# Early feed-forward tile and weight units, a reordered end of attention, and the last batch's value sums normalised on ScalarE

## The diff under test

- x1's first tile of batch 0 is loaded, and its statistics and normalised rows are made, during the last attention window; the second block begins with its transposes. The tiles xt and xn are shared by both blocks.
- The first three weight units are loaded, cast (ScalarE) and split (VectorE) in pieces of 128x512 in the last window, into early_hi and early_lo.
- At the end the first tile's transposes run ahead of the last pair's product, and the second tile's transposes after two of the projections.
- In the last batch the value sums are multiplied with the reciprocals on ScalarE, in four pieces a half head, instead of one GpSimd operation.

```diff
@@ sync, window
+                else:
+                    sp.dma_start(xt[0][:], dram["x1"][NT]).then_inc(x_in[0], 16)
...
+                    if last and h % 4 == 0 and h // 4 < N_EARLY:
+                        if h:
+                            sp.wait_ge(early_lo_done, h)
+                        sp.dma_start(early_stage, dram["w"][N_ATT_UNITS + UNIT_ORDER[h // 4]]).then_inc(early_in, 16)
@@ tensor, end of attention
-            for r in range(8 - LAG, 8):
-                use_pair(NB - 1, H - 1, r)
-
-            for u in range(NT):
+            def tail_rows(u, places):
+
                 pe.wait_ge(o_ready, NB * 2 * H - 1 + u)
                 for fc in range(KC):
-                    if u or fc >= 2:
-                        pe.wait_ge(r_lo, R_END + KC * u + fc - 1)
-                    transpose_chunk(s_exp[fc % 2][:], lambda g: o_rows[:, TG * u + g, :], fc).then_inc(tp_full, 1)
-                pe.wait_ge(r_lo, R_END + KC * (u + 1))
-                for g in range(TG):
-                    if u:
-                        pe.wait_ge(wk_free, g + 1)
-                    if u == 0 and g == 0:
-                        pe.wait_ge(gate_in, NB * 32)
-                    projection(work(g), TG * u + g, range(KC)).then_inc(wk_full, 1)
+                    if fc >= len(places):
+                        pe.wait_ge(r_lo, R_END + KC * u + fc - len(places) + 1)
+                    transpose_chunk(places[fc % len(places)], lambda g: o_rows[:, TG * u + g, :], fc).then_inc(tp_full, 1)
+
+            def tail_projection(n):
+                if n >= TG:
+                    pe.wait_ge(wk_free, n - TG + 1)
+                pe.wait_ge(r_lo, R_END + KC * (n // TG + 1))
+                projection(work(n % TG), n, range(KC)).then_inc(wk_full, 1)
+
+            for r in range(8 - LAG, 7):
+                use_pair(NB - 1, H - 1, r)
+            tail_rows(0, [work(g) for g in range(TG)])
+            use_pair(NB - 1, H - 1, 7)
+            pe.wait_ge(gate_in, NB * 32)
+            for n in range(2):
+                tail_projection(n)
+            tail_rows(1, [s_exp[g][:] for g in range(2)])
+            for n in range(2, GPB):
+                tail_projection(n)
@@ scalar
+                    dst = t["xn"] if b == NB else xt[u]
+                    nc.scalar.activation(dst[:, g, :], xt[u][:, g, :], ACT.Identity, scale=rstd[:, u, g:g + 1],
                                          bias=shift[:, u, g:g + 1]).then_inc(x_ready, 1)
+
+            def normalise_rows(b, h, half):
+
+                n = b * (2 * H) + 2 * h + half
+                if h % KC == 0:
+                    act.wait_ge(bg_full, bg_at[b, ("o", half, h // KC)] + 1)
+                act.wait_ge(o_ready, n)
+                act.wait_ge(sum_done, n + 2)
+                act.wait_ge(inv_done, n + 2)
+                for g in range(TG):
+                    ins = nc.scalar.activation(o_rows[:, TG * half + g, h * HD:(h + 1) * HD], o_sum[half][:, g, :],
+                                               ACT.Identity, scale=inv_l[half][:, g:g + 1])
+                ins.then_inc(o_ready, 1)
@@ scalar, window, behind the two exponentials of a step
+                        if last and r == 4 and h:
+                            normalise_rows(b, h - 1, 1)
+                        if last and r == 7:
+                            normalise_rows(b, h, 0)
+                        if (3, 4) <= (h, r) < ((4, 0) if last else (4, 4)):
                             normalise_x(b + 1, h - 3, [r % TG])
+                        if last and h % 4 == 1 and h // 4 < N_EARLY and r % 2 == 0:
+                            k, i = h // 4, r // 2
+                            act.wait_ge(early_in, 16 * (k + 1))
+                            nc.scalar.copy(early_piece(t["early_hi"], k, i),
+                                           early_stage[:, i * D:(i + 1) * D]).then_inc(early_hi_done, 1)
@@ gpsimd, window
-                        if h in (2, 3) and r == 1 and not last:
+                        if h in ((2,) if last else (2, 3)) and r == 1:
                             inverse_deviation(b + 1, h - 2)
-                        if r == 4 and (h or b):
+                        if r == 4 and (h or b) and (h == 0 or not last):
                             normalise(b if h else b - 1, (h - 1) % H, 1)
-                        if r == 7:
+                        if r == 7 and not last:
                             normalise(b, h, 0)
...
-            normalise(NB - 1, H - 1, 1)
@@ vector, window and end
+                        if last and h % 4 == 2 and h // 4 < N_EARLY and r % 2 == 1:
+                            k, i = h // 4, r // 2
+                            dve.wait_ge(early_hi_done, 4 * k + i + 1)
+                            nc.vector.tensor_tensor(early_piece(t["early_lo"], k, i), early_stage[:, i * D:(i + 1) * D],
+                                                    early_piece(t["early_hi"], k, i), ALU.subtract).then_inc(early_lo_done, 1)
-                        if not last and h in (1, 2) and r in (2, 3, 6, 7):
+                        if h in ((1,) if last else (1, 2)) and r in (2, 3, 6, 7):
                             statistics(b + 1, h - 1, [(2, 3, 6, 7).index(r)])
...
+            low_part(NB - 1, H - 1, 7)
+            tail_low(0)
+            take_pv(NB - 1, H - 1, 1)
+            for n in range(2):
+                tail_gated(n)
+            tail_low(1)
+            for n in range(2, GPB):
+                tail_gated(n)
@@ feed-forward
-    stage_of = ["gates", "tile"] + ["xn", "gates"] * 5 + ["gates"] * 4
+    stage_of = [None] * N_EARLY + ["gates", "xn"] * 4 + ["gates"] * 5
-    unit_at = {(0, m): m + 1 for m in range(1, 11)}
+    unit_at = {(0, m): m + 1 for m in range(2, 11)}
@@ feed-forward, sync
-            sp.dma_start(xt[0][:], dram["x1"][NT]).then_inc(x_in[0], 16)
-            for n in range(2):
-                load_unit(n)
+            load_unit(N_EARLY)
             sp.dma_start(gate[0], dram["gates"][1, 0:1].rearrange("b k n -> (b k n)").partition_broadcast(P)).then_inc(gate_in[0], 16)
-            load_unit(2)
-            sp.wait_ge(w_lo, 2)
             sp.dma_start(xt[1][:], dram["x1"][NT + 1]).then_inc(x_in[1], 16)
@@ feed-forward, vector
-            statistics(0, 0, range(TG))
-            normalise(0, 0)
-            low_of_unit(0)
             for fc in range(KC):
                 split_norm(0, 0, fc)
-            low_of_unit(1)
             batch(0)
```

More of the change, by code:

```diff
@@ L60 @@
 ]
+UNIT_ORDER = [s[k] + i for s in SITES for i in range(s["chunks"] // KC) for k in ("up", "down")]
+N_EARLY = 3
 C_ADA = 0
@@ L89, in sem @@
         return ctx.enter_context(nc.semaphore(name))
-    wa_hi = sb("wa_hi", [P, N_ATT_UNITS, KC, D], F16)
-    wa_lo = sb("wa_lo", [P, N_ATT_UNITS, KC, D], BF16)
-    xt = [sb(f"xt{u}", [P, TG, D], F32) for u in range(NT)]
+    wp_hi = sb("wp_hi", [P, KC, D], F16)
+    wp_lo = sb("wp_lo", [P, KC, D], BF16)
+    wa_hi = [t["early_hi"][:, u] for u in range(U_PROJ)] + [wp_hi[:]]
+    wa_lo = [t["early_lo"][:, u] for u in range(U_PROJ)] + [wp_lo[:]]
+    xt = t["xt"]
     xr4 = sb("xr", [P, KC, D], F32)
     xr = [xr4[:, i] for i in range(4)]
-    ada_stage = sb("ada_stage", [P, KC, D], F32)
+    ada_stage = t["xn"]
     stats = sb("stats", [P, NT, TG, 6], F32)
@@ L148, in attention, with early_piece @@
     bias_parts = [gate[0:NB, 0:D // 2].bitcast(BF16), gate[0:NB, D // 2:D].bitcast(BF16), bias3[:]]
+    early_stage = xt[1][:].rearrange("p g n -> p (g n)")
+    def early_piece(parts, k, i):
+        return parts[:, k].rearrange("p k n -> p (k n)")[:, i * D:(i + 1) * D]
     def work(i):
@@ L256, in attention @@
     k_rows = sem("k_rows")
+    early_in = sem("early_in")
+    early_hi_done = sem("early_hi_done")
+    early_lo_done = sem("early_lo_done")
     tp_full = sem("tp_full")
@@ L450, in cols_product @@
                     for k, (a, w) in enumerate(SPLIT):
-                        mm = nc.tensor.matmul(out, wa[w][:, U_QKV + c // KC, kc, c % KC * P:(c % KC + 1) * P],
+                        mm = nc.tensor.matmul(out, wa[w][U_QKV + c // KC][:, kc, c % KC * P:(c % KC + 1) * P],
                                               hh[a][u][:, kc, :], start=(kc == 0 and k == 0),
@@ L460, in rows_product @@
                     for k, (a, w) in enumerate(SPLIT):
-                        mm = nc.tensor.matmul(out, hh[a][u][:, kc, g * P:(g + 1) * P], wa[w][:, unit, kc, cols],
+                        mm = nc.tensor.matmul(out, hh[a][u][:, kc, g * P:(g + 1) * P], wa[w][unit][:, kc, cols],
                                               start=(kc == 0 and k == 0), stop=(kc == KC - 1 and k == 2))
@@ L471, in projection @@
                     for k, (a, w) in enumerate(SPLIT):
-                        mm = nc.tensor.matmul(out, hh[a][u][:, kc, g * P:(g + 1) * P], wa[w][:, U_PROJ, kc, :],
+                        mm = nc.tensor.matmul(out, hh[a][u][:, kc, g * P:(g + 1) * P], wa[w][U_PROJ][:, kc, :],
```

(79 more changed lines are left out.)

1 line of the change is left out of this document (removed).

## The program it belongs to

```python
h = layernorm(x, g1, be1) * (1.0 + scale_msa) + shift_msa
h = attention(h, Wqkv, bqkv, Wproj, bproj)      # softmax(q k^T / sqrt(32)) v, projected
x = x + gate_msa * h
h = layernorm(x, g2, be2) * (1.0 + scale_mlp) + shift_mlp
x = x + gate_mlp * (gelu(h @ W1 + b1) @ W2 + b2)
...
norm = where(mask, _layernorm(x) * (1.0 + scale) + shift, 0.0)
ssm_out = where(mask, gelu(norm @ ssm_w1 + ssm_b1) @ ssm_w2 + ssm_b2
                    + gelu(norm @ bwd_w1 + bwd_b1) @ bwd_w2 + bwd_b2, 0.0)
x = x + gate_msa * ssm_out
x = x + gate_mlp * (gelu_tanh((_layernorm(x) * (1.0 + scale_mlp) + shift_mlp) @ ff_w1 + ff_b1) @ ff_w2 + ff_b2)
```

## Baseline

| | |
|---|---|
| median of 3 runs | 2731.85 us (2727.21 to 2735.07) |
| the profiled execution's own time | 2723.52 us |
| its span | 2721.7 us |
| granted TensorE clock, mean | 0.981 |
| busy: PE, PEld | 2572.5 us (95%), 1303.9 us (48%) |
| busy: VectorE (DVE), ScalarE (ACT), GpSimd (POOL) | 1697.8 (62%), 993.5 (37%), 1193.5 us (44%) |
| DVE cast of a chunk (L1421), mean of 256 | 481 ns |
| DVE low part of a chunk (L1423), mean of 256 | 770 ns |

### Its profile

One profiled execution on the slowest core, in us unless ns is written; L12 is line 12 of the kernel. 1 busy time (PEld: TensorE's weight loads), 2 busy tenths in 40 slices (PEclk: granted clock), 3 DMA queues, 4 the chain that ended last, 5 costly groups with the idle time before them and its releaser, 6 DMA issues.

```text
span 2721.7 us, 47279 instructions
## 1 busy us (share of the span) xinstructions
PE 2572.5 (95%) x19228; PEld 1303.9 (48%) x19228; DVE 1697.8 (62%) x2466; ACT 993.5 (37%) x1722; POOL 1193.5 (44%) x791
## 2 busy tenths in 40 slices
PE   8788999999999998987699999999999999999997
PEld 3334565555555554444244444444444444444443
DVE  4378778887788778784573655436554365533654
ACT  4236556565556556554331121112211122111221
POOL 1057778987899779997201210002100021000310
PEclk9799999999999999998799999999999999999999
DMA  3131002210221102111431001000010000100001
GB/s 142 55 128 58 20 24 83 71 25 21 73 72 33 25 19 58 48 44 38 179 124 62 9 8 70 1 1 9 9 71 1 1 9 8 71 1 1 9 8 70
DMA packets 47479, 119.45 MB, mean 44 GB/s; under 512 B 10031, under 2 KB 10183, under 8 KB 41854
## 3 DMA queue, kind: packets, MB, share of 16 engines
q1 hardware_dynamic: 46238, 116.26, 13.2%
q10 hardware_dynamic: 1024, 0.13, 0.0%
HBM read 72.04 MB, written 18.96 MB: 33 GB/s over the span
## 4 chain that ended last, share of the span: by engine, by line
PE 50%; DVE 1%; DMA 0%; issue 0%; POOL 0%; DVEq 0%; POOLq 0%
PE hid L1288 24%; PE acc L1303 24%; PE tp L1268 2%; DMA fx<-x_dram 0%; DVE fh_lo L1423 0%; DVE fh_hi L1421 0%; DVE fgated L1476 0%; DVE fstats L1444 0%; DVE wf_lo L1432 0%; DVE xn L1459 0%; POOL frstd L1389 0%; DVE fx L1479 0%; DVE fmv L1449 0%; DVE fvar_eps L1451 0%; DVEq L1477 0%
## 5 line engine op out<-in xcount | busy, mean ns | idle before, releaser
L861 POOL TENSOR_TENSOR p_lo<-p 128x1024 f16<-128x1024 f32 x448 | 877.8, 1979 | 264.7 <-ACT p L767 264.4
L1005 DVE TENSOR_REDUCE neg_max<-s_max 128x1 bf16<-128x1024 f32 x512 | 616.6, 1219 | 168.6 <-PE s_max L552 161.0
L767 ACT ACTIVATE p<-s_exp 128x512 f32<-128x512 f32 x1024 | 562.6, 596 | 399.7 <-PE s_exp L569 389.8
L1338 ACT ACTIVATE fr<-hid,cols 128x512 f32<-128x512 f32 x256 | 176.1, 688 | 967.3 <-PE hid L1288 963.5
L1389 POOL TENSOR_TENSOR frstd<-fvar_eps,minus_half 128x4 f32<-128x4 f32 x25 | 25.6, 1023 | 1073.4 <-DVE fvar_eps L1451 1073.4
L1421 DVE CAST a_hi<-fr 128x512 f16<-128x512 f32 x256 | 123.2, 481 | 566.9 <-ACT fr L1338 564.3
L1288 PE MATMUL hid<-fh_hi,wf_hi 128*128 128x512 f16 x1024 | 389.1, 380 | 6.6 <-DVE fh_lo L1423 6.6
L1288 PE MATMUL hid<-fh_lo,wf_hi 128*128 128x512 bf16 x1024 | 389.1, 380 | 0.0
L1288 PE MATMUL hid<-fh_hi,wf_lo 128*128 128x512 f16 x1024 | 388.9, 380 | 0.0
L1303 PE MATMUL acc<-wf_hi,a_hi 128*128 128x512 f16 x1024 | 388.1, 379 | 0.0
L1303 PE MATMUL acc<-wf_lo,a_hi 128*128 128x512 bf16 x1024 | 388.1, 379 | 0.0
(11 more groups left out here) (192 smaller groups left out, 3018.6 us busy)
## 6 DMA issues: line engine op xcount, KB each, us to landing
fx<-x_dram SPq DMA_DIRECT2D x10, 1024.0 KB, 4.8
fgates<-in_w SPq DMA_DIRECT2D x10, 1024.0 KB, 4.8
xt<-in_x SPq DMA_DIRECT2D x8, 1024.0 KB, 9.2
q_st<-qk_hi SPq DMA_DIRECT2D x128, 64.0 KB, 2.0
k_st<-qk_hi SPq DMA_DIRECT2D x128, 64.0 KB, 2.0
xr<-in_x SPq DMA_DIRECT2D x32, 256.0 KB, 3.4
x_dram<-xr SPq DMA_DIRECT2D x32, 256.0 KB, 2.4
out<-fx SPq DMA_DIRECT2D x8, 1024.0 KB, 5.2
```

The costliest lines, as they stand in the source:

```text
L767: nc.scalar.activation(p32[:, r % RING, i % 2, :], s_exp[i % 2][:], ACT.Exp, scale=SCALE).then_inc(exp_done, 1)
L861: nc.gpsimd.tensor_tensor(p_lo[r % RING][:].rearrange("p c n -> p (c n)"), flat, flat.bitcast(BF16)[:, 1::2], ALU.subtract).then_inc(lo_po ...
L1005: nc.vector.tensor_reduce(neg_max[:, e, i:i + 1], s_max[(SM_USES * h + i) % 2][:], AX_XY, ALU.max, negate=True).then_inc(sm_free, 1)
L1338: nc.scalar.activation(r32[n % 4][:], src, func, bias=bias, scale=scale).then_inc(r32_full, 1)
```

## Measured

About level: a run takes 0.32% less time than it did.

The changed kernel takes 2719.18 us (median of 10 runs, 2712.60 to 2724.64) against 2727.72 us (median of 10, 2718.61 to 2735.07) for the kernel before: a ratio of 0.9968, 95% interval 0.9955 to 0.9982. It is faster by 0.3%, some 8.5 us, where 29 us had been forecast.

A forecast was written before the change was run, and what follows sets the result against it. The last window was taken as paced by GpSimd, the unchanged rest of the feed-forward as bound by TensorE. Savings of 11 + 4 + 14 = 29 us, all on the path, gave 2703 us, range 2691 to 2717.

The forecast's parts named there:

- The last window: Last batch's attention window: paced by GpSimd, about 16 us a head; the change was counted to save 11 us there.
- the relief of GpSimd: Last window: o_rows products leave GpSimd, up to 1.2 us a head or 20 us, of which 11 us were counted.
- twelve casts and twelve subtractions: Last window: ScalarE gets twelve weight casts, VectorE twelve subtractions; named without a separate time.
- The strongest way to the other side: Last window: ScalarE waiting for VectorE's sums delays exponentials 3 us a head; window loses 28 us, kernel near 2742; slower 0.02.
- The end of attention: First to fifth projection: the new order fills gaps, first tile's transposes run before the last pair; 4 us saved.
- Between the blocks: Chain before the up products, 21.7 us: only barrier, transposes and four chunk splits remain, about 7 us; 14 to 15 saved.
- the first up products may start at the lower clock: Start of the second block's up products: they may still run at the lower clock; no size given.

## Review

### Why the prediction was wrong

The direction was right. The size was not: 29 us were forecast, 8.5 us came (2719.18 us against 2727.72). The forecast of 2703 us was counted from 2731.85 us, the median of three runs; the median of ten is 4.1 us lower.

The last window is taken here from ScalarE's cast of the row of maxima for its first head to that for its last; each head has one such cast, at the same place in every kernel. All windows are from one profiled execution of each kernel.

**The last window, forecast 11 us shorter, became 15.0 us longer (233.2 to 248.2 us).** This is the step that failed, and by itself it is 26 us. It went wrong twice: the relief of GpSimd was sized 8.4 us too high, and the work added to VectorE, 17.6 us of window, had no term in the sum.

First, the relief of GpSimd. The forecast read GpSimd as the pacer, as it waited only 13 us of 260, and booked 11 of the 20 us that its value sums took there. With the sums alone moved to ScalarE the window went from 233.2 to 230.6 us, and the whole kernel had a ratio of 0.9983 (0.9970 to 0.9996) to the kernel before, about 4.6 us by the interval's middle. TensorE was busy 207 of the 233 us and idle for 26.6, and what ended its idle time was mostly VectorE and not GpSimd. Its waits in the window of the kernel before (us in total, times, longest):

```profile
PE pv L590 <- DVE inv_l L1022: 13.2, 19, 1.2
PE pv L590 <- POOL p_lo L861: 7.3, 13, 1.1
PE pv L590 <- DVE p_lo L1011: 2.0, 2, 1.4
PE s_max L552 <- DVE neg_max L1005: 1.6, 5, 0.5
```

With the sums moved, its waits for GpSimd's low parts fell from 7.3 to 2.7 us, and those for VectorE stayed (16.8 and 16.9 us). GpSimd's low parts also grew from 1944 to 2008 ns in the mean.

Second, and this is the main cause, the work brought forward into the window was in part named but given no price. The forecast wrote of twelve casts and twelve subtractions, and left out the statistics, the deviations and the tile's normalisation. In the changed kernel VectorE's busy time in the window rose by 17.7 us (189.0 to 206.7), and the window is 17.6 us longer than with the sums alone moved (248.2 against 230.6). Without the early tile's preparation the window was 7.9 us shorter (240.3 against 248.2 us), without the early units 9.1 us (239.1), and without just the twelve subtractions 11.0 us (237.2). With the subtractions gone, the kernel had a ratio of 0.9932 (0.9907 to 0.9957) to the kernel before, against the changed kernel's 0.9968. The casts on ScalarE and the megabyte loads behind the same units cost nothing that can be seen: with them the window was 237.2 us, without them 239.1. The window grew by about what VectorE's work grew, although VectorE had been idle for a fifth of it.

How the work turns into lost time is seen in the timeline of VectorE of the changed kernel (start, duration, operation), early in the window:

```profile
1052.28 0.68 DVE L1005 BATCH_NORM_STATS2 stats<-xt 128x6 f32<-128x512 f32 x1
...
1053.41 1.77 DVE L1012 TENSOR_SCALAR var_eps<-mv 128x4 f32<-128x4 f32 x1
1055.09 1.21 DVE L1057 TENSOR_REDUCE neg_max<-s_max 128x1 bf16<-128x1024 f32 x1
1056.22 1.21 DVE L1063 TENSOR_TENSOR p_lo<-p 128x1024 f16<-128x1024 f32 x1
1057.36 0.68 DVE L1015 TENSOR_TENSOR h_lo<-bg,h_hi 128x512 bf16<-128x512 f32 x1
1057.96 1.21 DVE L1057 TENSOR_REDUCE neg_max<-s_max 128x1 bf16<-128x1024 f32 x1
1059.09 0.80 DVE L1105 TENSOR_TENSOR early_lo<-xt,early_hi 128x512 bf16<-128x512 f32 x1
```

and in that of PE at the same time:

```profile
1056.36 0.61 PE L572 MATMUL s_max<-k_st,q_st 96*128 96x512 f16 x2 [1.87 <-DVE neg_max L1057]
1059.22 1.04 PE L572 MATMUL s_max<-k_st,q_st 96*128 96x512 f16 x2 [1.13 <-DVE neg_max L1057]
```

VectorE has no gap. The maxima that free TensorE's score banks come late behind the inserted instructions, TensorE stands for 1.87 and 1.13 us, and the scores for the exponentials, the exponentials and GpSimd's low parts come late too. TensorE's waits in the whole window of the changed kernel:

```profile
PE pv L610 <- DVE inv_l L1074: 15.4, 21, 1.7
PE s_max L572 <- DVE neg_max L1057: 5.1, 7, 1.9
PE pv L610 <- DVE p_lo L1063: 3.8, 4, 1.2
...
PE pv L610 <- POOL p_lo L914: 1.8, 4, 0.6
PE s_max L579 <- DVE neg_max L1057: 1.1, 2, 0.7
```

For VectorE it waited 25.4 us, where it had waited 16.8 before, and without the twelve subtractions 20.0. Behind the two gaps shown its granted clock falls: from 0.96 in 1045 to 1060 us to 0.73 in the next 15 us, and 0.77 again in 1090 to 1105, where the kernel before has 1.00. Over the window TensorE was busy 8.9 us longer for the same matmuls and idle 6.1 us longer, the two parts of the 15.0 us. In stretches of 3 us it is 0.99 from 1056 to 1059 us and 0.50, the lower level of 1.2 GHz, from 1059 to 1065. The runs do not separate the clock from the waits: the runs that left early work out had both less idle time and a higher mean clock (TensorE idle 32.7 us and clock 0.95 in the changed kernel, 27.0 us and 0.98 without the subtractions). With the sums back on GpSimd and the early work kept, nearly the same window (247.2 us) had more idle time and a higher clock (34.8 us and 0.97). The Trainium skill, page "TensorE: Matmul & The Clock Gate", section "HAM oscillation — how this bites in real kernels", describes a kernel in which TensorE waits for loads between its groups of matmuls and each group then starts at the lower rate. The trace agrees in that the clock fell behind gaps, but these were short waits of 0.8 to 1.9 us for VectorE, close together, and no wait for a load.

**The strongest way to the other side was the wrong one.** It was said that ScalarE, waiting in order for VectorE's sums, would hold up the exponentials by about 3 us a head. ScalarE waited 1.1 us for reciprocals in 260 us. Putting the sums back on GpSimd, with the rest of the change kept, made the kernel slower (2723.96 against 2719.18 us), and the window about the same (247.2 and 248.2 us). The four small activations of a half head take 0.95 us in a row. A window that loses time was a real possibility; what lost it was the early work on VectorE.

**The end of attention, forecast 4 us shorter, became 6.0 us shorter.** The stretch from the last head's cast of maxima to the second block went from 64.9 to 58.9 us. Before, the first four projections and the second tile's transposes with their waits took 18.3 us. Now the third projection starts 9.1 us after the first, the second tile's transposes between them, and has no wait ahead of it, and the fifth starts 15.1 us after the first. The reading of that stretch was off in one place: it took 3.0 us for each of four projections and 6 us for transposes and gaps, but the first projection took 4.7 us, with a granted clock of 0.54 in its first 3.3 us, and transposes and gaps took 4.7 us. In the changed kernel the first projection has the full clock (1.00) and takes 3.0 us. The other 2.9 us were gained between that cast and the first projection (29.4 to 26.5 us). The two effects, of the order and of the clock, were not run apart.

**Between the blocks, forecast 14 to 15 us shorter, it became 14.0 us shorter.** From the second block's first VectorE instruction to the first up product it was 21.60 and is 7.62 us: the tile's load, its statistics and normalisation and the first unit's split are gone (10.0 us), and four chunk splits of about 1.06 us are left. The other 4.0 us is that the first two of these splits had taken 3.1 us each. That the first up products may start at the lower clock was also right: it was 0.59 from 1326.2 to 1333.3 us.

What remains open: one profile was taken of each kernel, and the last window's first cast of maxima lies anywhere between 1011.5 and 1023.5 us in the eight. In the second and third batches, whose work is the same in all eight kernels, the same fifteen heads took 267.9 to 269.5 and 269.3 to 271.9 us, but for one of 276.6 us (the kernel with statistics instructions). Against that scatter the 8 to 11 us of the early work stand out, and the 2.6 us of the sums and the 0.8 us between subtractions and statistics instructions do not. From that cast on the changed kernel gained only 4.0 us in the profiles (15.0 lost, 6.0, 14.0 gained, 1.0 lost), where the medians give 8.5 us (4.9 to 12.3 by the interval). The profiles have the rest ahead of that cast, in work that did not change, and why it stands in the medians too is not shown.

VectorE's busy time alone does not give the window either: it was 202.1 us without the tile's preparation and 201.9 us with statistics instructions in the subtractions' place, and the windows were 240.3 and 247.4 us. What else decides (where the instructions stand, and when the clock falls) was not isolated. Other places for the early work in the window were not tried.

### What to carry to other kernels

Work moved forward into a busy stretch has to be priced on the engine that does it, by that engine's free time in that stretch and by who waits behind it in its instruction order. 14 us saved at a block's start cost 17.6 us in the stretch before it, through statistics and subtractions on an engine that was 81% busy there. Taking work off the fullest engine need not give its time back: here it was 2.6 us of window for 20 us of sums, as TensorE had waited for that engine only 7.3 us. What another engine waits for says more than how full each is. Where TensorE is kept busy by a chain of short hand-overs, gaps can cost a second time through a lower clock: here 6.1 us more idle time came with 8.9 us more busy time.

### What the runs showed of the hardware that was not expected

A VectorE operation of 4 elements a partition (var_eps at 1053.41 us) took 1.77 us, where the same kind of operation took 0.17 us in the second block of the kernel before. GpSimd was in a low part at that time, in the timeline of the changed kernel:

```profile
1053.26 1.90 POOL L914 TENSOR_TENSOR p_lo<-p 128x1024 f16<-128x1024 f32 x1 [1.78 <-ACT p L809]
```

It ended at 1055.16 and var_eps at 1055.18. The subtractions with two operands in SBUF ranged from 679 to 2118 ns, and statistics instructions with one operand of the same size from 678 to 687 ns. The Trainium skill, page "SBUF — State Buffer", section "Who interferes with whom", says that a VectorE instruction with two SBUF inputs, or in a 2-port mode, and a GpSimd instruction that reads SBUF exclude each other for the whole instruction; the trace agrees for the subtractions. For var_eps, which has one input in SBUF, the matching ends are all that the trace shows; whether it ran in a 2-port mode cannot be read from it. What surprised is that with one-operand instructions in the subtractions' place the window was 247.4 us against 248.2: the stretched durations were conspicuous and cost almost nothing, while the presence of the instructions cost 10 us.
